# Second attention: all projection units of a group between its transposed probabilities and its values

**Trace summary.** How to read it: one execution, slowest core, us unless ns; L and a number is a source line. 1 busy time by engine, 2 the same in 40 slices (tenths; PEclk the granted TensorE clock), 3 DMA queues, 4 the chain that set the end, 5 groups by cost and what they waited for, 6 DMA issues and landing times. The chain is left out here.

```text
span 1208.1 us, 18308 instructions
## 1 busy us (share of the span) xinstructions
PE 1119.0 (93%) x7376; PEld 843.7 (70%) x7382; DVE 552.8 (46%) x1120; ACT 457.1 (38%) x870; POOL 261.1 (22%) x241
## 2 busy tenths in 40 slices
PE   7999999999999999899999998997799986698958
PEld 5557777777777777678777886673477764578846
DVE  5003222222225453426474225767345556657678
ACT  4324333344543333321103222850345567145221
POOL 0001111000000000504335641962020000463253
PEclk9999999999999999999999999999899998799979
DMA  8023423142423332606422316340726442220031
GB/s 318 19 90 123 152 85 142 54 160 88 160 88 125 114 107 88 200 10 202 133 79 79 96 35 253 140 148 35 305 103 231 171 178 80 79 62 1 1 95 46
DMA packets 57844, 141.11 MB, mean 117 GB/s; under 512 B 5280, under 2 KB 14624, under 8 KB 53152
## 3 DMA queue, kind: packets, MB, share of 16 engines
q1 hardware_dynamic: 46816, 110.58, 26.8%
q10 hardware_dynamic: 10944, 29.36, 6.5%
HBM read 101.12 MB, written 38.80 MB: 116 GB/s over the span
## 5 line engine op out<-in xcount | busy, mean ns | idle before, releaser
L150 PE MATMUL bank<-ahead_ctx_hi,ahead_w_hi 128*128 128x512 f32 x384 | 160.5, 418 | 10.4 <-DVE ahead_w_lo L707 8.4
L150 PE MATMUL bank<-ahead_ctx_hi,ahead_w_lo 128*128 128x512 f32 x384 | 151.4, 394 | 0.0
L150 PE MATMUL bank<-ahead_ctx_lo,ahead_w_hi 128*128 128x512 f32 x384 | 151.1, 394 | 0.0
L736 DVE CUSTOM_DVE_ANT_0 xa_prob<-bank,xa_bias 128x512 f32<-128x512 f32 x64 | 41.7, 690 | 175.3 <-PE bank L548 165.4
L150 PEld LDWEIGHTS bank<-ahead_ctx_hi,ahead_w_hi 128*128 128x128 f32 x384 | 72.9, 190 | 55.9 <-issue 42.2
L150 PE MATMUL bank<-xa_wv_hi,ahead_ctx_hi 128*128 128x512 f32 x256 | 104.4, 408 | 0.0
L361 ACT ACTIVATE xa_v<-bank 128x512 f32<-128x512 f32 x64 | 38.3, 599 | 174.6 <-PE bank L150 174.6
L150 PE MATMUL bank<-xa_wv_lo,ahead_ctx_hi 128*128 128x512 f32 x256 | 101.2, 395 | 0.0
L150 PE MATMUL bank<-xa_wv_hi,ahead_ctx_lo 128*128 128x512 f32 x256 | 101.0, 394 | 0.0
L237 ACT ACTIVATE ahead_staging<-bank 128x512 f32<-128x512 f32 x64 | 38.0, 594 | 165.0 <-PE bank L150 161.2
L150 PEld LDWEIGHTS bank<-ahead_ctx_hi,ahead_w_lo 128*128 128x128 f32 x384 | 72.7, 189 | 16.1
(11 more groups left out here) (298 smaller groups left out, 2366.8 us busy)
## 6 DMA issues: line engine op xcount, KB each, us to landing
ahead_staging<-in_ff_w SPq DMA_DIRECT2D x32, 512.0 KB, 4.6
ahead_kv_d<-ahead_staging ACTq DMA_DIRECT2D x64, 256.0 KB, 2.0
xa_kv<-ahead_kv_d SPq DMA_DIRECT2D x8, 2048.0 KB, 8.0
xa_ctx_raw<-in_ctxT SPq DMA_DIRECT2D x32, 256.0 KB, 3.4
ahead_ctx_d<-ahead_ctx_hi SPq DMA_DIRECT2D x6, 1024.0 KB, 5.7
ahead_ctx_d<-ahead_ctx_lo SPq DMA_DIRECT2D x6, 1024.0 KB, 7.5
ahead_ctx_hi<-ahead_ctx_d ACTq DMA_DIRECT2D x6, 1024.0 KB, 6.0
ahead_ctx_lo<-ahead_ctx_d ACTq DMA_DIRECT2D x6, 1024.0 KB, 8.8
```

The lines of the kernel that those rows point to most:

```text
L150: last = pe.matmul(out, lhsT[i], rhs[j], start=start and n == 0, stop=stop and n == 2)
L736: dve.tensor_tensor_reduce(prob[:, slot, :], core.bank[BS[r]][:, :], bias[:, :], -scale, 3.0e38, ALU.add, ALU.min, neg_max[:, slot:slot + ...
```

**Starting point.**

| what | value |
|---|---|
| time, median of 3 runs | 1210.91 us (1210.46 to 1212.35) |
| profiled execution: its own time / its span | 1209.89 us / 1208.1 us |
| TensorE busy in the span | 1119.0 us (93%) |
| VectorE, ScalarE, GpSimd busy in the span | 552.8, 457.1, 261.1 us |
| groups of the second attention, first scores to last values | 869.5 to 1027.5 us |
| TensorE busy from 910 to 990 us, granted clock | 76.86 of 80 us, 1.00 |
| TensorE busy from 990 to 1027 us, granted clock | 25.22 of 37 us, 0.91 |

**Task.**

```python
def _L1_xattn_ref(H, T, mask, Wq, Wk, Wv, Wo):
    q = shape(H @ Wq, Lq) * dph ** (-0.5)
    k = shape(T @ Wk, Lkv)          # T: the context, known from the start
    v = shape(T @ Wv, Lkv)
    scores = jnp.einsum('bhqd,bhkd->bhqk', q, k)
    ext = (1.0 - mask.astype(scores.dtype))[:, None, None, :] * jnp.finfo(scores.dtype).min
    scores = scores + ext
    attn = jax.nn.softmax(scores.astype(jnp.float32), axis=-1).astype(scores.dtype)
    out = jnp.einsum('bhqk,bhkd->bhqd', attn, v)
    return out.transpose(0, 2, 1, 3).reshape(B, Lq, INNER) @ Wo
...
x = x + _L0_xattn_ref(...)
x = x + _L0_attn_ref(...)
x = x + _L0_ffn_ref(...)
x = x + _L1_xattn_ref(_layernorm(x, axis=-1), ctx_1024, mask_BxS2_ik0, ...)
x = x + _L1_attn_ref(...)
x = x + _L1_ffn_ref(...)
```

**Patch.**

`ahead_units(G)` gives TensorE and ScalarE, for each group, how many units stand between the scores of G + 1 and the transposes of G, and how many between the transposes and the values of G. Before, the n units of a group were split between the two places, the larger half first: (2, 1) for three and (1, 1) for two. Now all n stand in the second place. The numbers of units per group, their banks, the copies and the DMAs stay.

```diff
                 third = max(0, left - 2 * 11)
                 n = max(0, min(2 + (G < third), left - 2 * G - min(G, third)))
-                return n - n // 2, n // 2
+
+                return 0, n
```

**Estimate beforehand.** TensorE was taken as the bound in the second attention's groups with units, 10.18 us each. Groups 1 to 10 pay 10 x 0.95, nearly 10 us, with nothing given back: 1220.5 us, range 1217 to 1224, slower 0.93.

**Outcome.** Change in run time: +1.3%.

The changed kernel takes 1225.87 us (median of 4 runs, 1225.42 to 1226.31) beside 1211.63 us for the kernel before (1210.46 to 1212.66): ratio 1.0127, 95% interval 1.011 to 1.0144, 14.2 us slower. The profiled execution took 1225.42 us.

What follows compares the result with a forecast made beforehand.

Steps and rivals of the forecast that it cites:

- Main cause: Groups 1 to 10: the early unit covered the softmax; without it TensorE stands idle about 0.9 us in each group.
- the shared bank: Transposes need it emptied by VectorE's copy of values, ending at 902.66; they start near 902.8, TensorE idle about 0.9 us.
- The sum over groups 1 to 10: Second attention, groups with units: each cycle ends 0.9 to 1.0 us later; 10 x 0.95, nearly 10 us; group 0 nothing.
- The way out that the prediction named: Contiguous units shed changeovers, hide copies of transposed probabilities and pay for the idle microsecond: 1211 us; same 0.05, faster 0.02.
- Nothing gives it back, groups 11 to 15 follow the same order as before: Groups 11 to 15 have no units and keep their order, the next stage begins behind a barrier: no time regained.

**Why the prediction was right in its mechanism and wrong in its time.**

The forecast was 1220.5 us, 1217 to 1224, slower. The kernel became slower and took 1225.87 us, outside the range. The miss of 5.4 us adds up from 2.4 us in groups 11 to 15, 0.7 us by which the kernel before was slower beside it (1211.63) than the 1210.91 us that the forecast started from, 0.4 us in groups 0 to 10, and a remainder of 1.9 us that falls to stages which the change does not touch.

**Main cause, forecast and shown: 9.97 of the 14.2 us.** The projection unit (2.72 us of matmuls) that stood between the scores and the transposes covered the softmax of the group. ScalarE runs its exps in program order behind the copy of the preceding group's last unit; without the covering unit TensorE reaches the transposes before their rows are ready and stands idle for 1.02 us in each such group. The cycle of a group with two units went from 10.17 to 11.11 us. With the exps alone moved in front of the unit copies on ScalarE, and TensorE's new order kept, the cycle was 10.02 us and the kernel took 1208.08 us beside 1211.94 us for the kernel before. The Trainium skill, page "PSUM — Partial Sum Buffer", section "Engine vs sequencer instructions", says that the queues of ScalarE, VectorE and GpSimd are strictly first in, first out. The trace agrees: the first exp of group 2 starts at 902.63 us, behind the copy of 902.14 us, although VectorE had the maxima of its four rows at 894.88 us.

**What holds the transposes: half right.** The prediction named the shared bank, which VectorE empties in the middle of normalising. With that copy alone moved ahead of all normalising the cycle fell from 11.11 to 10.66 us, so the bank was 0.45 of the 0.94 us. (The time fell to 1214.22 us beside 1211.94, but by much that is not the cycle's: groups 11 to 15 took 32.68 us instead of 36.70.) The other half is the chain behind the exps: the rows must be normalised, and ScalarE copies the transposed rows only behind the fourth exp.

**The sum over groups 1 to 10: right in its total, in part by luck.** Forecast 10 x 0.95 us, nearly 10; measured 9.97 us, and 9.87 us in a second execution. With the new order in groups 6 to 10 alone five cycles cost 4.69 us. But the terms of the forecast do not add up to 0.95 us. It let TensorE fall idle near 901.9 us, where its own figures give 899.74 + 2.31 = 902.05 us. It set the start of the transposes 3.06 us behind the copy of the last unit, as measured, and then 2.43 us for the transposes and 5.44 us for two units, which makes a cycle of 10.93 us, 0.75 more than before; ten of these would have made 1218.4 us. The 2.43 us of the transposes were counted, in the kernel before, from a unit's copy at 904.77 us, while the transposes had begun at 904.57 us; with these 0.2 us the terms come to 0.95 us. Two more terms were missed: group 0 gained 0.24 us, and group 3 lost 0.88 us beyond the others. There ScalarE issues the two loads of the next context ahead of its exps and stands for 0.77 us; with the exps moved in front of these loads too, group 3 lost only 0.31 us beyond the others.

**The way out that the prediction named did not pay.** Contiguous units were to save changeovers and to hide the copies of the transposed probabilities. With the exps moved, so that the idle time was gone too, the cycle was 0.15 us shorter than before the change (10.02 against 10.17); the idle time cost about a microsecond.

**"Nothing gives it back, groups 11 to 15 follow the same order as before": the step that failed.** It put these groups at no change. Their order is the same, but they took 36.70 instead of 34.29 us, and 37.15 us in the second execution. In both, TensorE's clock fell to the lower level in the second pair of transposes of group 11 (these 8 matmuls took 1.94 us instead of 1.12), which before the change happened only behind a wait of 2.6 us for a DMA in group 13. The fall cost more than the sum of the five groups shows: groups 11, 12, 14 and 15 lost 3.9 us (4.4 in the second execution), and group 13 gave 1.5 us of it back, with a shorter wait for the DMA (1.7 us). The prediction had no term for the clock.

Why the clock falls there is not settled. The local activity is the same (2.11 us busy of 4), and the wait just ahead of it too (1.55 us). With the new order in the first six or in the last five unit groups alone, groups 11, 12, 14 and 15 were as before at a clock of 1.00; only with all of them did it fall, in two traces of two. The Trainium skill, page "TensorE: Matmul & The Clock Gate", section "A second HAM failure mode: psum-queue depth-cycling", reports of one kernel, which cycles through banks of PSUM, that frequent short idles between its groups of matmuls made the clock swing between its two levels. This case agrees in part at most: with such an idle in every group the clock stayed at 1.00 up to the values of group 10 (910.5 to 1002.9 us), and it fell only behind it.

**The rest of the miss is not the change's.** 1211.63 + 9.97 + 2.41 = 1224.0 us, the end of the range; the remaining 1.9 us lie with stages whose instructions are unchanged. Those spread between executions: the stages behind the attention took 184.02 us in one trace of the changed kernel and 180.42 us in another. Measured a second time the same kernel took 1220.52 us, the forecast's own figure, beside 1211.96 us for the kernel before: ratio 1.0071 against 1.0127. So whether the time lay in the range hung on the measurement too. The slower measurement has the lower mean granted clock over the whole program (0.966 to 0.969 in its four executions, 0.972 to 0.977 in the six of the second; 0.970 to 0.979 in those of the kernel before); why the two differ stays unexplained.

**What to carry to other kernels.**

Filler work is worth what it covers, not how long its unbroken run is: before moving it, write down for each engine which instruction stands behind the filler in program order, since here the filler's last copy on ScalarE also held back the softmax that the filler was to cover. If the filler must stand late, move the head of the next chain (the exps) in front of the filler's drain: that gave back all of the loss, while freeing the shared bank sooner gave back half of the cycle's. Look in the trace before the change for a place that already has the new order: group 11 had no unit between its scores and its transposes, and TensorE waited there 1.55 us for the copy of values. And give the thinly filled stage behind a loop a term of its own in the range: here it lost 2.4 to 2.9 us to the lower clock, though its instructions were the same and the cause is not settled.

**What the runs showed of the hardware that was not expected.**

The clock of TensorE did not follow from the work just ahead of it alone: behind two stretches of 4 us with 2.11 us of the same matmuls it was 1.00 in the kernel before and 0.50 in the changed one. Behind the groups with units it fell only where ten of them had the idle microsecond, not where five had it. At the lower level the 64 small matmuls of the values took 1.94 us instead of 1.10. A wait of 1.92 us was followed by a stretch at 0.57 in one kernel, and one of 1.91 us at the same place was not in another.
